# Small rank products padded to 128-row stationaries, and new orders, in a graph network kernel

### Which function is being tuned?

```python
# per graph: x [512,128], adj [512,512]
# L0: relations
A = [adj, adj, shift, adj.T, adj.T, shift.T, eye]
y = max_r(A[r] @ (x @ W[r,:128] + W_edges[r] @ W[r,128:])) + b;      x = ln(x + y)
# L1: two GCN layers with a skip
h = bn1(x);  o = lrelu(adj @ (h @ w1) + b1);  o = lrelu(adj @ (bn2(o) @ w2) + b2)
x = ln(x + o + adj @ (h @ w_skip) + b_skip)
# L2: GIN
x = ln(x + relu(((1 + eps) * x + adj @ x) @ W1 + b1) @ W2 + b2)
# L3: convolution of 17 taps, distance messages, GRU
h = relu(bn1(conv1(x)));  x_conv = relu(bn2(conv2(h)) + x)
s = x @ w_se.T + b_se;    A = exp(-|s_i - s_j|^2)
msg = relu(x @ w_msg.T + b_msg);  x_nmp = A @ msg
gi = [x_conv, x_nmp] @ w_ih.T + b_ih;  gh = x @ w_hh.T + b_hh
r, z = sigmoid(gi_r + gh_r), sigmoid(gi_z + gh_z);  n = tanh(gi_n + r * gh_n)
x = ln(x + (1 - z) * n + z * x)
```

### Which lines change?

The rank stationaries and their right sides become 128 rows high, with zeros below: the ones and the bias rows, the distance rows, and for the relations a copy of the row sums for each tile, in which a mask keeps that tile's 32 rows (`sum_tiles`, on VectorE). The features and the messages have one bias product for a whole bank where they had four. The gates are taken in the order reset, update, input, where update was last. The lists of the steps of all engines and of the loads have new orders; of those, the loads and the end of TensorE's list are shown.

```diff
-        rank_out = sb("rank_out", [2, NB - 3 * C], F16)
-        ones2 = sb("ones2", [2, P], F16)
+        rank_out = sb("rank_out", [P, NB - 3 * C], F16)
+        ones2 = sb("ones2", [P, P], F16)
+        dist_rows = sb("dist_rows", [P, GRAPHS, 2, N], BF16)
...
-            b.left_rows, b.right_rows = own("left_rows", [KD, N], BF16), own("right_rows", [KD, N], BF16)
+            b.sum_tiles = own("sum_tiles", [P, T, P], F16)
+            b.left_rows, b.right_rows = dist_rows[:, g, 0], dist_rows[:, g, 1]
...
-                step(nc.gpsimd.memset(ones2[:], SX))
+                step(nc.gpsimd.memset(ones2[:], 0.0))
...
+                nc.gpsimd.memset(ones2[0:2], SX).then_inc(s["ones_done"], 1)
...
+
+            def pads():
+                v.memset(rank_out[:], 0.0).then_inc(s["pads_done"], 1)
+                v.memset(dist_rows[:], 0.0).then_inc(s["pads_done"], 1)
...
+
+            def sum_tiles(g):
+
+                b = graph[g]
+                dve.wait_ge(s["sum_rows_done"], g + 1)
+                dve.wait_ge(s["consts_loaded"], 16)
+                v.tensor_tensor(b.sum_tiles[:], b.bank[2].bitcast(F16)[:, 0:P].unsqueeze(1).to_broadcast([P, T, P]),
+                                mask_sb[:, MASK_TILE:MASK_TILE + T].unsqueeze(2).to_broadcast([P, T, P]), ALU.mult)\
+                    .then_inc(s["sum_tiles_done"], 1)
...
                 dve.wait_ge(s["featT_psum"], g + 1)
-                v.tensor_copy(graph[g].right_rows[:], graph[g].bank[3].bitcast(BF16)[KD_RIGHT:KD_RIGHT + KD, 0:N])\
+                dve.wait_ge(s["pads_done"], 2)
+                v.tensor_copy(graph[g].right_rows[0:KD], graph[g].bank[3].bitcast(BF16)[KD_RIGHT:KD_RIGHT + KD, 0:N])\
                     .then_inc(s["right_done"], 1)
...
                     pe.wait_ge(s["rel_read"], T * g + t - 1)
-                sum_rows = quadrant(b.sum_rows[:], t)
+                sum_rows = b.sum_tiles[:, t]
                 with_ax, with_atx = W("rel", 0, 2 * C), W("rel", 2 * C, 2 * C)
-                nc.tensor.matmul(second[:, 0:3 * C], sum_rows, quadrant(rank_rel[:], t)[:, 4 * C:], start=True,
-                                 stop=False)
+                nc.tensor.matmul(second[:, 0:3 * C], sum_rows, rank_rel[:, 4 * C:], start=True, stop=False)
                 product(second[:, 0:3 * C], nodes(b.xT, t), W("rel", 4 * C, 3 * C), False, True)
-                nc.tensor.matmul(first, sum_rows, quadrant(rank_rel[:], t)[:, 0:4 * C], start=True, stop=False)
+                nc.tensor.matmul(first, sum_rows, rank_rel[:, 0:4 * C], start=True, stop=False)
                 hi_times(first[:, 0:2 * C], tile(b.ax[0], t), with_ax)
...
+                pe.wait_ge(s["ones_done"], 1)
...
-                                 rank_out[:, RANK_GIN:].unsqueeze(1).to_broadcast([2, T, C]), start=True, stop=False)
+                                 rank_out[:, RANK_GIN:].unsqueeze(1).to_broadcast([P, T, C]), start=True, stop=False)
...
-                for t in range(T):
-                    dst = b.bank[1][:, 4 * t:4 * t + 4]
-                    nc.tensor.matmul(dst, ones2[:], rank_out[:, C:RANK_GIN], start=True, stop=False)
-                    last = product(dst, nodes(b.x3T_pair, t), W("se"), False, True)
+                pe.wait_ge(s["ones_done"], 1)
+                whole = b.bank[1][:, 0:4 * T].rearrange("p (t d) -> p t d", t=T)
+                nc.tensor.matmul(whole, ones2[:], rank_out[:, C:RANK_GIN].unsqueeze(1).to_broadcast([P, T, 4]),
+                                 start=True, stop=False)
+                for t in range(T):
+                    last = product(whole[:, t], nodes(b.x3T_pair, t), W("se"), False, t == T - 1)
...
-                for t in range(T):
-                    dst = tiles(b.bank[2])[:, t]
-                    nc.tensor.matmul(dst, ones2[:], rank_out[:, 0:C], start=True, stop=False)
-                    last = product(dst, nodes(b.x3T_pair, t), W("msg"), False, True)
+                pe.wait_ge(s["ones_done"], 1)
+                nc.tensor.matmul(tiles(b.bank[2]), ones2[:], rank_out[:, 0:C].unsqueeze(1).to_broadcast([P, T, C]),
+                                 start=True, stop=False)
+                for t in range(T):
+                    last = product(tiles(b.bank[2])[:, t], nodes(b.x3T_pair, t), W("msg"), False, t == T - 1)
...
-                return (b.bank[1], 0), (b.bank[2], 2 * C), (b.bank[0], C)
+                return (b.bank[1], 0), (b.bank[0], C), (b.bank[2], 2 * C)
...
                 pe.wait_ge(s["nmp_lo_done"], g + 1)
-                for (bank, col), done in zip(gates_of(b), ("reset_psum", "input_psum", "update_psum")):
-                    if done == "update_psum":
+                for (bank, col), done in zip(gates_of(b), ("reset_psum", "update_psum", "input_psum")):
+                    if done == "input_psum":
                         times_hi(bank, W("ih_nmp", col, C), b.nmp[0])
...
-                (edges_load, 0), (edges_load, 1), (x_load, 0), (consts_load,), (at_load, 0, 0), (at_load, 0, 1),
-                (w_rel_load,), (a_load, 1, 0), (x_load, 1), (xT_load, 1), (w_gcn_load,), (at_load, 1, 1),
-                (at_load, 1, 0), (a_load, 1, 1), (biases_load,), (w_back_load,), (result_store, 0, 0),
+                (edges_load, 0), (edges_load, 1), (at_load, 0, 0), (consts_load,), (at_load, 0, 1), (x_load, 0),
+                (w_rel_load,), (w_gcn_load,), (biases_load,), (a_load, 1, 0), (at_load, 1, 0), (x_load, 1),
+                (at_load, 1, 1), (xT_load, 1), (a_load, 1, 1), (w_back_load,), (result_store, 0, 0),
...
-                (gin_aggregate_lo, 0), (gcn_second, 1), (gcn_second_lo, 1), (gin_hidden, 0), (gin_hidden_lo, 0),
-                (gin_out, 0), (gin_out_lo, 0), (gin_aggregate, 1), (gin_aggregate_lo, 1), (gin_hidden, 1),
-                (gin_hidden_lo, 1), (transpose_x3, 0), (conv1, 0), (features, 0), (conv1_lo, 0), (gin_out, 1),
-                (gin_out_lo, 1), (conv2_odd, 0), (conv2_even, 0), (feature_rows, 0), (transpose_x3, 1),
-                (conv2_even_lo, 0), (conv2_odd_lo, 0), (distances, 0, 0), (conv1, 1), (features, 1), (conv1_lo, 1),
-                (conv2_sum, 0), (distances, 0, 1), (distances, 0, 2), (conv2_sum_lo, 0), (conv2_odd, 1),
-                (distances, 0, 3), (feature_rows, 1), (conv2_even, 1), (distances, 1, 0), (distances, 1, 1),
-                (conv2_even_lo, 1), (messages, 0), (distances, 1, 2), (conv2_sum, 1), (distances, 1, 3),
-                (conv2_odd_lo, 1), (messages, 1), (nmp, 0), (conv2_sum_lo, 1), (gru_hidden, 0), (nmp_lo, 0),
-                (gru_update_x, 0), (gru_conv, 0), (gru_conv_lo, 0), (gru_nmp, 0), (gru_nmp_lo, 0), (gru_hidden, 1),
-                (nmp, 1), (gru_update_x, 1), (nmp_lo, 1), (gru_conv, 1), (transpose_y4, 0, 0), (transpose_y4, 0, 1),
-                (gru_conv_lo, 1), (gru_nmp, 1), (gru_nmp_lo, 1), (transpose_y4, 1, 0), (transpose_y4, 1, 1)])
+                (gcn_p2_lo, 1), (gin_aggregate, 0), (gin_aggregate_lo, 0), (gcn_second, 1), (gcn_second_lo, 1),
+                (gin_hidden, 0), (gin_hidden_lo, 0), (gin_out, 0), (gin_out_lo, 0), (gin_aggregate, 1),
+                (gin_aggregate_lo, 1), (gin_hidden, 1), (gin_hidden_lo, 1), (transpose_x3, 0), (conv1, 0),
+                (features, 0), (conv1_lo, 0), (gin_out, 1), (gin_out_lo, 1), (conv2_odd, 0), (feature_rows, 0),
+                (conv2_even, 0), (transpose_x3, 1), (distances, 0, 0), (conv2_even_lo, 0), (distances, 0, 1),
+                (conv1, 1), (features, 1), (conv1_lo, 1), (conv2_odd_lo, 0), (distances, 0, 2), (conv2_sum, 0),
+                (distances, 0, 3), (messages, 0), (feature_rows, 1), (conv2_sum_lo, 0), (conv2_odd, 1),
+                (distances, 1, 0), (conv2_even, 1), (conv2_even_lo, 1), (distances, 1, 1), (gru_hidden, 0), (nmp, 0),
+                (distances, 1, 2), (distances, 1, 3), (gru_update_x, 0), (nmp_lo, 0), (messages, 1), (gru_conv, 0),
+                (gru_conv_lo, 0), (gru_nmp, 0), (gru_nmp_lo, 0), (conv2_sum, 1), (conv2_sum_lo, 1), (conv2_odd_lo, 1),
+                (nmp, 1), (nmp_lo, 1), (gru_hidden, 1), (transpose_y4, 0, 0), (transpose_y4, 0, 1), (gru_update_x, 1),
+                (gru_conv, 1), (gru_conv_lo, 1), (gru_nmp, 1), (gru_nmp_lo, 1), (transpose_y4, 1, 0),
+                (transpose_y4, 1, 1)])
```

More of the change, by code:

```diff
@@ L258, in adj_resnorm @@
         names = """consts_loaded edges_loaded w_rel_loaded w_gcn_loaded biases_loaded w_back_loaded
-            zeros_done memsets_done idents_done vectors_done edge_psum rel_rows_done rank_rel_done w_rel_hi_done
+            zeros_done memsets_done ones_done idents_done vectors_done edge_psum rel_rows_done rank_rel_done w_rel_hi_done
             w_rel_scaled w_rel_lo_done shift_psum bias_rows_done shift_rows_done shift_rows_hi_done rank_rows_done
@@ L263, in adj_resnorm @@
             at_hi_done at_lo_done a_hi_done a_lo_done x_hi_done xT_hi_done xT_scaled x_bias_done
-            sum_cols_done a_psum xT_psum sum_psum sum_rows_done ax_psum ax_hi_done ax_lo_done atx_psum atx_hi_done atx_lo_done
```

(119 more changed lines are left out.)

5 lines of the change are left out of this document (removed).

### What did one profiled run look like?

One profiled execution on the slowest core, in us unless ns is written; L12 is line 12 of the kernel. 1 busy time (PEld: TensorE's weight loads), 2 busy tenths in 40 slices (PEclk: granted clock), 3 DMA queues, 4 the chain that ended last, 5 costly groups with the idle time before them and its releaser, 6 DMA issues.

```text
span 139.9 us, 2214 instructions; the slowest of 8 cores (137.5 to 139.9 us)
## 1 busy us (share of the span) xinstructions
PE 120.4 (86%) x741; PEld 68.4 (49%) x741; DVE 93.1 (67%) x271; ACT 82.1 (59%) x178; POOL 69.9 (50%) x118
## 2 busy tenths in 40 slices
PE   6979999999799979999786799699999999999210
PEld 1857444444244425446451488567757644344100
DVE  0058456999888797997998239613364715888881
ACT  3275888901939486597764870765568571833441
POOL 5279769994091840046335289726967376000000
PEclk9999999999999999999999959999999999999855
DMA  2999999810000000000000000000000000000022
GB/s 63 200 287 239 321 334 351 288 63 0 2 0 0 5 0 0 0 0 0 5 0 2 0 0 5 0 0 0 0 5 0 0 0 5 0 0 0 0 75 75
DMA packets 4714, 8.13 MB, mean 58 GB/s; under 512 B 320, under 2 KB 2624, under 8 KB 4576
## 3 DMA queue, kind: packets, MB, share of 16 engines
q1 hardware_dynamic: 4704, 8.00, 19.3%
HBM read 7.48 MB, written 0.52 MB: 57 GB/s over the span
## 4 chain that ended last, share of the span: by engine, by line
PE 65%; DVE 19%; DMA 5%; issue 4%; ACT 3%; SPq 1%; ACTq 0%; DVEq 0%
PE psum L1350 19%; PE psum L1340 6%; PE psum L1341 5%; DMA at_in<-in_adjT_dram 5%; PE psum L1345 4%; PE psum L1334 4%; PE psum L1346 4%; DVE stats L1004 4%; PE psum L1410 3%; PE psum L1389 3%; PE psum L1336 2%; PE psum L1335 2%; PE psum L1363 2%; PE psum L1480 2%; DVE psum L1015 2%
## 5 line engine op out<-in xcount | busy, mean ns | idle before, releaser
L380 POOL TENSOR_TENSOR w_lo<-w_raw,w_hi 128x544 f16<-128x544 f32 (+4 forms) x9 | 12.5, 1402 | 18.8 <-ACT w_raw L609 18.8
L609 ACT ACTIVATE pair_hi<-psum 128x256 f16<-128x256 f32 (+1 forms) x15 | 6.8, 478 | 11.7 <-PE psum L1350 10.8
L1189 DVE SCALAR_TENSOR_TENSOR a_in<-psum,at_in 128x512 f32<-128x512 f32 x8 | 5.4, 687 | 10.3 <-ACT psum L824 10.3
L1345 PE MATMUL psum<-h_hi,w_hi 128*128 128x256 f16 (+1 forms) x52 | 11.9, 276 | 0.0
L1346 PE MATMUL psum<-h_hi,w_lo 128*128 128x256 f16 (+1 forms) x52 | 11.8, 274 | 0.0
L380 POOL TENSOR_TENSOR a_lo<-a_in,a_hi 128x512 f16<-128x512 f32 x8 | 9.2, 1156 | 5.0 <-ACT a_hi L609 4.9
L1350 PE MATMUL psum<-at_hi,pair_lo 128*128 128x512 f16 x32 | 9.2, 380 | 0.8 <-DVE pair_lo L1109 0.8
L1069 DVE TENSOR_REDUCE row<-psum 128x128 f32<-128x896 f32 x8 | 8.6, 1084 | 1.6 <-PE psum L1350 1.6
L1340 PE MATMUL psum<-at_hi,pair_hi 128*128 128x512 f16 x24 | 9.1, 380 | 0.5 <-ACT pair_hi L737 0.5
L1341 PE MATMUL psum<-at_lo,pair_hi 128*128 128x512 f16 x24 | 9.1, 379 | 0.0
L723 ACT ACTIVATE pair_hi<-row,shift,rstd 128x128 f16<-128x128 f32 x16 | 6.6, 482 | 3.8 <-DVE shift L1044 3.8
(11 more groups left out here) (245 smaller groups left out, 360.4 us busy)
## 6 DMA issues: line engine op xcount, KB each, us to landing
w_raw<-in_weights_dram SPq DMA_DIRECT2D x1, 2050.0 KB, 18.4
at_in<-in_adjT_dram SPq DMA_DIRECT2D x4, 512.0 KB, 9.8
a_in<-in_adj_dram SPq DMA_DIRECT2D x2, 512.0 KB, 12.4
bias_sb<-in_biases_dram SPq DMA_DIRECT2D x1, 578.0 KB, 12.9
row<-in_x_dram SPq DMA_DIRECT2D x2, 256.0 KB, 7.8
out_dram<-row SPq DMA_DIRECT2D x4, 128.0 KB, 2.0
w_raw<-in_weights_dram SPq DMA_DIRECT2D x1, 448.0 KB, 9.5
row<-in_xT_dram SPq DMA_DIRECT2D x1, 256.0 KB, 11.3
```

What stands on the lines that cost most here:

```text
L380: return nc.gpsimd.tensor_tensor(dst, src, hi, ALU.subtract)
L609: return nc.scalar.activation(dst, src, ACT.Copy, scale=scale)
L1345: nc.tensor.matmul(dst, weights[0], hi, start=start, stop=False)
```

### What were the times without the change?

| what | value |
|---|---|
| time, median of 3 runs | 141.69 us (141.21 to 142.14) |
| the profiled execution's own time | 141.64 us |
| its span, slowest core | 139.9 us |
| PE (TensorE) busy | 120.4 us, 86%, 741 products |
| DVE (VectorE) busy | 93.1 us, 67% |
| ACT (ScalarE) busy | 82.1 us, 59% |
| POOL (GpSimd) busy | 69.9 us, 50% |
| chain of waits | PE 65%, DVE 19%, DMA 5%, issue 4%, ACT 3% |
| mean granted clock of the slowest core | 0.958 |
| DVE, one operation on 128x512 float32 | 0.687 us mean (L930, L1189) |
| PE, starts of the first tile's feature products with 128 rows | 92.26, 92.30, 92.33 us |
| PE, the first GIN output's rank product, its piece of the chain | 0.54 us (L1604) |
| PE, pieces of the chain that hold distance products (L1666) | 6, of 1 or 2 products |

### Faster or slower?

Faster: a run takes 4.9% less time than it did.

The changed kernel takes 134.5 us (median of 4 runs, 134.11 to 134.98) against 141.58 us; the ratio is 0.951 (95% interval 0.948 to 0.954), 7.1 us less.

What follows compares the result with a forecast made beforehand. TensorE was taken to end the waits, holding 65% of the chain. Its gains of 8.1 us, less 1.8 for VectorE, gave 141.7 - 6.3, rounded to 135.2 us, range 132.0 to 138.2.

Steps and rivals of the forecast that it cites:

- pauses and of products saved: On TensorE: about 0.10 us pause at each change of the stationary's rows; features also save three products.
- Messages, features, distances, GIN output: On TensorE, both graphs: messages give 1.7 us, features 1.3, distance products 1.2, two output products about 0.5.
- Messages: Four message tiles took 1.73 us; with 128 rows everywhere they give back 0.86 us a graph, 1.7 in all.
- features: From first bias product to next convolution product: 0.99 us becomes some 0.4, giving 1.3 for both graphs.
- The GIN output: Two output products on TensorE give about 0.5 us.
- The relations: A tile takes 1.94 us between rank products, its 3,584 columns are worth 1.51; eight tiles give 3.4 us.
- 1.8 taken off for VectorE: Two masked copies of about 0.7 us on busy VectorE, ahead of the first rank product, cost 1.8 us.
- The new orders I count as nothing: The other new orders of the step lists, besides gates and adjacency load, are worth 0 us.
- The earlier adjacency load: Loading the adjacency earlier at the start is counted as nothing.
- The gates: The gates' new order moves the last wait from update to input, with as many steps behind it.
- the sum of 6.3 us: Whole kernel: net gain subtracted from 141.7 us, after 1.8 us is taken off 8.1 us.

### Why was the prediction right?

**The main cause.** A product whose stationary has 2, 32 or 36 rows, between products of 128 rows, cost TensorE a pause of about 0.1 us before and behind it, and TensorE set the end of most stages. The change made these stationaries 128 rows high. With the old small stationaries and everything else of the change, the kernel took 141.19 us; with the change whole, 134.5: the products are worth 6.7 us in the new orders. About 1 us of that is not the pauses but TensorE's clock: with the old stationaries most cores, the slowest among them, had a granted clock of about 0.86 between 80 and 92 us, and with the change none had. Between cores at 1.00 there, the way from the first relation product to the end took 113.4 us with the old stationaries and 107.7 with the change, 5.7 us less. Why the clock fell is open.

That it is the change of rows that costs shows in the chain of work that ended last in the kernel before, where a lone distance product (36 rows, 512 columns) holds 0.32 us and two in a row 0.53. The second of two alike adds only its columns:

```profile
91.37 0.32 PE psum L1666
...
95.50 0.53 PE psum L1666 x2
```

The Trainium skill, page TensorEngine Tiling (Array Packing), section Tiling Modes, says that changing the tiling mode drains TensorE. The traces agree that there is a pause, of about 0.1 us at each change: a distance product of 36 rows held TensorE 0.31 us, one of 128 rows with the same 512 columns 0.21. That a stationary of few rows sets another mode, and that the pause is a drain, no run here shows.

**The rows, not the number.** The prediction spoke of pauses and of products saved. With four bias products a bank again, each of 128 rows, the kernel took 133.99 us, no more than with one (134.5): merging them is worth nothing here.

**Messages, features, distances, GIN output: predicted 4.7 us, measured 4.4, about 0.9 of it the clock.** The prediction read each from the timeline of before. With only the relations put back to 32 rows the kernel took 136.79 us, and with all products put back 141.19: the difference, 4.4 us, is what these four are worth. On cores with a granted clock of 1.00 in the third layer, the way from the first relation product to the end is 109.9 and 113.4 us in these two kernels, 3.5 us apart. Messages went from 1.73 to 0.88 us a graph and features from 0.99 to 0.33, both as predicted (the prediction's own numbers give 1.2 us for the features, where it wrote 1.3). The GIN output, put at 0.5 us, was read too high: its 0.54 us in the chain came from the stretch in which the granted clock fell; on a core with the full clock it was 0.32, some 0.1 us more than the columns of one product.

**The relations: predicted 3.4 us, less 1.8 taken off for VectorE, measured 2.3.** That is 136.79 against 134.5 us; in the trace it is 53.63 against 51.40. TensorE did gain the 0.42 us a tile; 1.1 us of the eight tiles' 3.4 were lost again, all in the first graph's stage. The place was another than predicted. The prediction took the 1.8 us off for masked copies in front of the first rank product; the first copy ended at 23.97 us, while TensorE had other products up to 25.12 and began the relations at 25.45. What was lost was lost later: 0.66 us in one wait for the column sums that VectorE makes behind its low parts and maxima, since TensorE now came there sooner. The rest of the 1.1 us is not traced.

**"The new orders I count as nothing": right in the sum only.** New orders with old products took as long as before (ratio 1.000): a start 2.5 us later against 2.4 us less behind it. But with the new products in the old orders the kernel took 137.88 us, 3.4 less than before and not 6.7. There VectorE was busy 13.56 of 14 us while the relations ran, and TensorE waited 1.7 us for the second masked copy; of the relations' 3.4 us none arrived on the slowest core (55.06 us to the third layer's transposes, 54.62 before), whose granted clock fell to 0.86 behind that wait, and 0.5 to 1.0 us on the others. So the new orders are worth 3.4 us, together with the products alone; the sum of 6.3 us was right because of a step that it set at zero. (In that run the masked copies stood where the old lists left room; another place for them wasn't tried.)

**The earlier adjacency load, also counted as nothing, cost time.** The first adjacency went ahead of x and the constants, and ScalarE's list began with a step that waits for the constants, its table load of 1.28 us behind that wait. The relations began at 25.45 us instead of 22.41 on the slowest core. With these two places put back the kernel took 133.15 us, some 1.3 us less than with the change whole. Of the rest of the late start, the larger part is the transposes of x (0.85 us), which the new order of TensorE's list put between the transposes of the adjacency and the relations.

**The gates.** The prediction saw as many steps behind the last wait as before. With the old order the kernel took 134.16 us: the same.

Together: 6.7 us with the products (5.7 from the products themselves, about 1 from the clock), and in the orders a late start of 2.5 to 3 us against gains of as much in the later stages. The pauses were right as the mechanism. That the time came out 0.7 us below the forecast was luck in part: too much taken off for VectorE, and a clock that the prediction didn't have, make up for the 4.7 us of the four other items, of which 3.5 are theirs, and for a start that lost time. (141.7 - 6.3 is 135.4, where the prediction wrote 135.2.)

### What carries over to other kernels?

Look in the timeline for the distance between starts around products whose stationary has fewer rows than their neighbours'; where it exceeds the columns' time on the bounding engine, pad the stationary and the rows of the moving side with zeros to 128: the added rows cost TensorE no time here (0.21 us for 512 columns). Then ask which engine is next: here the padding was worth 3.4 us in the old lists of steps and 6.7 us in the new ones, of which about 1 us came with the clock. Before putting a large load ahead of a small one, see who waits for the small one, and what stands behind that wait, as the table load did.
